# Gram products of a DLRM tower: one product per sample on a quarter of the array instead of one per pair of samples on half of it

### What is the reference?

```python
e = jnp.stack([tbl_0[ids[:, 0]], ..., tbl_38[ids[:, 38]]], axis=1)   # 512 x 39 x 64
gram = jnp.einsum('bfd,bgd->bfg', e, e)
row, col = jnp.triu_indices(39, k=1)
z = gram[:, row, col]                                                # 512 x 741
h = jnp.concatenate([z, dense_ctx], axis=1)                          # 512 x 757
h = jnp.maximum(h @ W_top1 + b_top1, 0.0)                            # 512
h = jnp.maximum(h @ W_top2 + b_top2, 0.0)                            # 256
y = h @ W_top3
```

### Which lines change?

`GW`, the width of a pair, is gone. Each sample has a product of its own, 39 columns against 39; the two samples of a pair write to partitions 0 to 38 and 64 to 102 of the same bank, and with the two halves of the contraction partitions four products fall on four different quarters of the array. A bank now takes 39 columns per pair instead of 78, so a half of a tile is evicted in three batches of 11, 11 and 10 pairs in place of six. The gram buffers of all four tiles, half as wide, lie in `shared`; the repacks read the same number of bytes from other addresses. The 16 warm-up products write to the two `wide_ps` banks in place of `gram_ps`.

```diff
--- before.py
+++ after.py
@@ -9,11 +9,12 @@
 TILES = BATCH // TILE
 PAIRS = TILE // 2
 HALF = TILE // 2
-GW = 2 * FIELDS
 HALF_PAIRS = PAIRS // 2
-BATCH_PAIRS = [6, 6, 5, 5, 5, 5]
+COLUMN_TILE = 64
+GRAM_ROWS = COLUMN_TILE + FIELDS
+BATCH_PAIRS = [11, 11, 10]
 GRAM_BATCHES = len(BATCH_PAIRS)
-assert sum(BATCH_PAIRS) == HALF_PAIRS and max(BATCH_PAIRS) * GW <= 512
+assert sum(BATCH_PAIRS) == HALF_PAIRS and max(BATCH_PAIRS) * FIELDS <= 512
 DENSE = 16
 H1, H2 = 512, 256
 M1, M2 = H1 // 128, H2 // 128
@@ -170,8 +171,8 @@
 
 
         PARTS_WORDS, IDS_WORDS = RING * KC_MAX * PARTS_W, LOT_RING * LOT_MAX * BATCH
-        GRAM_WORDS = GW * PAIRS
-        shared = sb("shared", [128, max(PARTS_WORDS + IDS_WORDS, 2 * GRAM_WORDS)])
+        GRAM_WORDS = FIELDS * PAIRS
+        shared = sb("shared", [128, max(PARTS_WORDS + IDS_WORDS, TILES * GRAM_WORDS)])
         zT = sb("zT", [128, TILES, 2, CHUNKS, PAIRS])
         w1_sb = sb("w1_sb", [128, CHUNKS, H1])
         w2_sb = sb("w2_sb", [128, M1, H2])
@@ -189,9 +190,8 @@
 
         hot_words = sb("hot_words", [128, AHEAD * KC_MAX * BATCH // 2])
         hot = hot_words[0:TP, :].bitcast(bf16).rearrange("p (i k b) -> p i k b", i=AHEAD, k=KC_MAX)
-        gram_words = [shared[0:GW, GRAM_WORDS * t:GRAM_WORDS * (t + 1)] for t in range(2)]
-        gram_words += [hot_words[0:GW, 0:GRAM_WORDS], sb("last_gram", [GW, GRAM_WORDS])[:, :]]
-        grams = [words.rearrange("p (n j) -> p n j", n=GW) for words in gram_words]
+        grams = [shared[0:GRAM_ROWS, GRAM_WORDS * t:GRAM_WORDS * (t + 1)].rearrange("p (n j) -> p n j", n=FIELDS)
+                 for t in range(TILES)]
 
 
         parts_words = shared[0:TP, 0:PARTS_WORDS]
@@ -261,7 +261,7 @@
             for h in range(2):
                 eng.wait_ge(gram_out[h], GRAM_BATCHES * (t + 1))
             for at, rows, g0, n in blocks:
-                src = grams[t][FIELDS * s:FIELDS * s + rows, FIELDS * s + g0:FIELDS * s + g0 + n, :]
+                src = grams[t][COLUMN_TILE * s:COLUMN_TILE * s + rows, g0:g0 + n, :]
                 eng.dma_start(zT[at:at + rows, t, s, 0:n, :].rearrange("r c j -> r (c j)"),
                               src.rearrange("r c j -> r (c j)")).then_inc(done, 16)
 
@@ -363,7 +363,7 @@
             for q in range(GRAM_BATCHES):
                 pr = batch_pairs(q)
                 eng.wait_ge(gram_done[h], GRAM_BATCHES * t + q + 1)
-                src = gram_bank(GRAM_BATCHES * t + q, h)[0:GW, 0:GW * len(pr)].rearrange("r (j n) -> r n j", n=GW)
+                src = gram_bank(GRAM_BATCHES * t + q, h)[0:GRAM_ROWS, 0:FIELDS * len(pr)].rearrange("r (j n) -> r n j", n=FIELDS)
                 at = HALF_PAIRS * h + pr[0]
                 copy(grams[t][:, :, at:at + len(pr)], src).then_inc(gram_out[h], 1)
 
@@ -538,9 +538,12 @@
                         pe.wait_ge(h1_out, M1 * t)
                     for c, j in enumerate(batch_pairs(q)):
                         for h in range(2):
-                            pair = embT[DIM * h:DIM * h + DIM, t, GW * j:GW * (j + 1)]
-                            ins = nc.tensor.matmul(gram_bank(n, h)[0:GW, GW * c:GW * (c + 1)], pair, pair,
-                                                   start=True, stop=True)
+                            for s in range(2):
+                                at = FIELDS * (2 * j + s)
+                                sample = embT[DIM * h:DIM * h + DIM, t, at:at + FIELDS]
+                                ins = nc.tensor.matmul(gram_bank(n, h)[COLUMN_TILE * s:COLUMN_TILE * s + FIELDS,
+                                                                       FIELDS * c:FIELDS * (c + 1)], sample, sample,
+                                                       start=True, stop=True)
                             if j == batch_pairs(q)[-1]:
                                 ins.then_inc(gram_done[h], 1)
 
@@ -589,8 +592,8 @@
 
             pe.wait_ge(warm_zeros, 1)
             zero_words = h1[:, 0, :].bitcast(bf16)
-            for _ in range(WARM_PRODUCTS):
-                nc.tensor.matmul(gram_ps[0][:, 0:512], zero_words[:, 0:128], zero_words[:, 512:1024], start=True, stop=True)
+            for i in range(WARM_PRODUCTS):
+                nc.tensor.matmul(wide_ps[i % 2][:, :], zero_words[:, 0:128], zero_words[:, 512:1024], start=True, stop=True)
             for step in STEPS:
                 if step[0] == "hot":
                     look_up(step[1])
```

### What did one profiled run look like?

The page is one execution under the profiler, slowest core; times in us unless marked ns, Lnnn a source line. Parts: engine busy times, 40 slices in busy tenths (PEclk is TensorE's granted clock), DMA queues, the critical chain, the costliest instruction groups (busy, mean ns, idle before and its releaser), DMA issues.

```text
span 133.6 us, 4524 instructions
## 1 busy us (share of the span) xinstructions
PE 126.9 (95%) x1944; PEld 115.1 (86%) x1944; DVE 80.5 (60%) x173; ACT 69.2 (52%) x131; POOL 83.6 (63%) x90
## 2 busy tenths in 40 slices
PE   5999999999999999999999999589999999997993
PEld 2379999898999989989998998579999999757691
DVE  1799999999999999999600778580000245500000
ACT  4269387667959548458123777471222456412222
POOL 1677777778778888887777789778778500270000
PEclk9999999999999999999999999999999999999999
DMA  3898787857868683759945115233332100050000
GB/s 122 278 335 242 230 237 213 262 102 263 246 181 276 174 263 66 199 125 334 332 60 167 29 34 139 71 79 76 88 74 56 28 1 5 0 134 5 0 0 1
DMA packets 11890, 18.46 MB, mean 138 GB/s; under 512 B 3986, under 2 KB 5560, under 8 KB 11870
## 3 DMA queue, kind: packets, MB, share of 16 engines
q1 hardware_dynamic: 8866, 15.00, 35.8%
q0 software_dynamic: 2688, 2.81, 10.7%
q10 hardware_dynamic: 316, 0.36, 0.9%
HBM read 16.37 MB, written 0.00 MB: 123 GB/s over the span
## 4 chain that ended last, share of the span: by engine, by line
PE 90%; ACT 2%; DMA 2%; SPq 2%; issue 1%; DVE 1%
PE gram_ps L503 46%; PE wide_ps L563 19%; PE gram_ps L542 10%; PE gram_ps L593 5%; PE wide_ps L542 4%; PE turn_ps L522 3%; DMA zT<-last_gram 2%; SPq L265 2%; ACT embT L414 2%; PE gram_ps L577 1%; PE turn_ps L585 1%; DVE last_gram L368 0%; ACT hot_words L414 0%; DVE h L402 0%; ACT h L448 0%
## 5 line engine op out<-in xcount | busy, mean ns | idle before, releaser
L342 POOL DMA_INDIRECT emb<-tbl,idx x72 | 76.9, 1068 | 24.9 <-issue 21.6
L503 PE MATMUL gram_ps<-hot_words,shared 125*64 125x256 bf16 x1116 | 62.3, 273 | 0.0
L503 PEld LDWEIGHTS gram_ps<-hot_words,shared 125*64 125x64 bf16 x1116 | 60.4, 110 | 1.3 <-issue 0.7
L396 DVE TENSOR_SCALAR hot_words<-chunk_of 125x1024 bf16<-125x1024 f16 x93 | 34.6, 433 | 0.1
L433 ACT ACTIVATE chunk_of<-shared,first_row 125x512 f16<-125x512 int32 x41 | 26.8, 712 | 7.9 <-DMA shared<-ids_hot 7.7
L563 PEld LDWEIGHTS wide_ps<-zT,w_sb 128*128 128x128 f32 x224 | 25.5, 192 | 2.7 <-issue 1.5
L563 PE MATMUL wide_ps<-zT,w_sb 128*128 128x128 f32 x224 | 26.2, 276 | 1.4 <-ACT hot_words L414 0.7
L358 DVE COPY embT<-turn_ps 64x256 f32<-64x256 f32 (+1 forms) x12 | 4.5, 379 | 24.5 <-PE turn_ps L522 24.3
L414 ACT ACTIVATE embT<-turn_ps 64x256 f32<-64x256 f32 (+1 forms) x36 | 13.5, 375 | 9.0 <-PE turn_ps L522 8.4
L383 DVE TENSOR_TENSOR shared<-shared 125x512 f32<-125x512 f32 (+1 forms) x21 | 15.5, 736 | 2.7 <-DMA shared<-tbl 2.6
L441 ACT ACTIVATE h<-wide_ps,b_sb 128x128 f32<-128x128 f32 x16 | 5.9, 367 | 19.4 <-PE wide_ps L563 19.4
(11 more groups left out here) (28 smaller groups left out, 48.9 us busy)
## 6 DMA issues: line engine op xcount, KB each, us to landing
shared<-ids_hot SPq DMA_DIRECT2D x9, 512.0 KB, 5.1
shared<-tbl SPq DMA_DIRECT2D x12, 224.0 KB
shared<-tbl SPq DMA_DIRECT2D x9, 280.0 KB
w_sb<-w SPq DMA_DIRECT2D x7, 256.0 KB
emb<-tbl,idx POOLq DMA_INDIRECT x72, 2.5
shared<-ids_hot SPq DMA_DIRECT2D x2, 256.0 KB
w_sb<-w SPq DMA_DIRECT2D x1, 512.0 KB
shared<-tbl SPq DMA_DIRECT2D x12, 26.0 KB
```

The source lines that it names most:

```text
L342: pool.indirect_dma_start(out=emb[:, DIM * row:DIM * (row + 1)], out_offset=None, in_=tables[ORDER[GROUP_AT[k] + i]], in_offset=bass.Indir ...
L396: ins = nc.vector.tensor_scalar(hot[:, s % AHEAD, k:kc:kc // 2, :], chunk_of[:, s % AHEAD, :, :], float(k), None, ALU.is_equal)
L503: ins = nc.tensor.matmul(gram_ps[g % 2][DIM * h:DIM * h + DIM, at:at + 256].rearrange("d (t b) -> d t b", t=TILES), upper[:, i, a, k, :, 1 ...
```

### What were the times without the change?

| What | Before |
|---|---|
| time, median of 3 (lowest to highest) | 135.81 us (135.56 to 138.26) |
| profiled execution: its time, its span | 135.44 us, 133.6 us |
| TensorE products busy | 126.9 us (95%), 1944 instructions |
| TensorE weight loads busy | 115.1 us (86%), 1944 instructions |
| VectorE, ScalarE, GpSimd busy | 80.5, 69.2, 83.6 us |
| gram products (L542) | 352 + 160 instructions, mean 230 ns |
| gram evictions of tile 3, ScalarE (78x468, 78x390) | 0.56 us, 0.51 to 0.56 us |
| gram evictions of tile 3, VectorE (78x468, 78x390) | 0.64 us, 0.56 us |
| granted TensorE clock | full in every slice |
| DMA issue to landing, median: gathers | 2.5 us |

### Did it help?

New time over old: 1.059, so slower.

The kernel became slower: 144.99 us (median of 4 runs, 143.11 to 146.77) against 136.66 us for the kernel before (135.56 to 138.26), a ratio of 1.059 with a 95% interval of 1.041 to 1.078. The prediction was 134.5 us with a range of 132.9 to 137.0. The profiled execution of the changed kernel took 143.11 us with a span of 141.3 us; before they were 135.44 and 133.6 us.

The account below looks back on a forecast made before the run. TensorE was taken to bound the grams. With full overlap 135.8 - 1.5 (last gram) - 0.5 (earlier grams) = 133.8 us, with loads in series 135.6; weighed, with more issue cost, to 134.5 us, range 132.9 to 137.0.

Parts of the forecast that it names:

- What bounds the grams: Grams before the change: TensorE is the limit, 64 products of a tile in 4.69 us, 36.6 ns for each of 128 records.
- The array's share: Gram products on four quarters: if all overlap, a record costs 8.7 ns plus some 4 ns of issue.
- The doubt over weight loads in one row half: Gram weight loads: if two of one row half can't overlap, 17.5 ns a record, a tile stays at 4.5 us.
- 3.2 us a tile: Grams: 256 records of 39 columns with full overlap take 3.2 us a tile, 1.5 us less.
- The other side: Grams: small instructions bound by issue, 22 ns a record, 5.6 us a tile, 139.6 us; slower by over 2%: 0.20.
- Off the path for gains: Three earlier grams: last gather, issued at 105.07, limits their gain to about 1 us; repacks probably leave 0.5 us.
- The evictions: Gram evictions: halved in number, 1.6 us per engine and tile; only the last, about 0.56 us, is on the path.

### Why was the prediction wrong?

**The main cause.** The change doubles TensorE's instructions in the grams, from 256 to 512 per tile, and they run faster than they can be brought in. In four places TensorE stops for 1.1 to 2.1 us, 6.6 us in all, until the next 16 KB of instructions is there. With one-record bfloat16 products on the same quarters, 256 instructions a tile, the kernel took 133.19 us; with each of these products issued twice, 512 a tile and nothing else changed, it took 145.64 us, as the changed kernel did with 144.99 us. The array work of the repeats is worth 5.2 us at most of these 12.45 us.

**What bounds the grams: right for the old kernel, not carried over.** I took TensorE for the limit at 36.6 ns a record, from the array's work. That is 256 instructions in 4.69 us, 18.3 ns each. Restarts behind a pause were 4.08 us apart for 254 instructions, 16.1 ns each. The kernel before thus used them barely slower than they came. This margin of about a tenth could not be seen in its profile, since nothing paused.

**The array's share: right in kind, a little too careful in size.** I expected four products on four quarters to overlap, at 8.7 ns plus 4 ns a record. The trace shows 11.2 ns in gram 3 (144 records in 1.61 us) as long as there are instructions. Grams 0 and 1 were slower even apart from their pauses: 13.54 us less 5.09 us of pauses is 8.45 us for 512 records, 16.5 ns each, only 0.7 us below the 9.12 us before. Why they don't reach the pace of gram 3 is not settled. The doubt over weight loads in one row half fell: they would have held a record at 17.5 ns. The Trainium skill, page "TensorE: Matmul & The Clock Gate", section "Wait — 56ns, not 53.3ns?", says that matmuls never start less than about 25 ns apart however small they are. The 11.2 ns here are less than half of that, with four quarters in use, so it is no floor for a packed stream.

**The step that failed: 3.2 us a tile.** I multiplied 256 records by a cost per record and took it for granted that the instructions would be at hand. Gram 3, the one that lies wholly on the path, took 4.35 us instead of the 3.2 I forecast, against 4.64 before: 0.3 us won instead of 1.5, because one pause of 1.51 us fell into it; without the pause it would be 2.84 us. Grams 0 and 1 together took 13.5 us, where the forecast comes to 6.4 us and the kernel before took 9.1.

**The other side: named, with the wrong mechanism and size.** My case for slower was a cost of issue of 22 ns for each record, 5.6 us a tile, 139.6 us in all. The loss isn't a cost per instruction; the first 432 instructions of gram 0 ran without a stop, 216 records in 3.5 us, and then came the stops. Two tiles back to back hurt most (+4.4 us), and the last tile, which follows slow layer 1 products, hardly at all. I had no term for the supply and gave the slower side only 0.20.

**Off the path for gains, on it for losses.** I expected the earlier tiles to bring little, since the last gather is issued at 105.07 us. For a gain that bound would have held: the last gather was issued at 105.10 us in the changed kernel, and the run with 256 instructions a tile, whose TensorE was ahead, waited up to 2.0 us for gathers. But a loss has no such bound. TensorE had no slack, so the 4.4 and 2.3 us of the early grams came through in full.

**The clock: missed.** The granted clock, full throughout before, was at the lower level, 1.2 GHz, through gram 2 and into layer 1. That cost layer 1 of tiles 0 and 1 1.4 us (14.17 against 12.75 us for the same 112 records) and the turns some 0.4 us. It is a second loss, not the first: grams 0 and 1 had lost 4.4 us mostly at a full clock, and in the run with bfloat16 products and 256 instructions a tile the clock fell too, layer 1 of tiles 0 and 1 took 14.94 us, and the kernel still took 133.19 us. Much of gram 2's 2.3 us probably goes with the clock as well: one pause of 0.28 us stands in it, while its 256 records kept TensorE busy for 6.50 us, against 8.35 us for the 512 of grams 0 and 1. No run separates the two. With products of 78 streamed columns in the changed kernel layer 1 went back to 12.74 us while the time was 145.64 us, but there grams 2 and 3 took 2.3 and 0.8 us more, so that run does not price the clock. Nor is it settled what lets the clock fall: in the changed kernel it fell at 83.2 us, behind two pauses; with bfloat16 products and 256 instructions a tile it fell at 77.0 us, as the first pause began; and with two small products ahead of each product of the kernel before it fell in gram 2, though grams 0 and 1 had no pause.

**The evictions: right.** Half as many, 1.6 us a tile on ScalarE and 1.8 us on VectorE, and only the last one, 0.57 us, on the path as before.

### What carries over to other kernels?

Count the instructions a stretch issues per microsecond, and not only the work in them. In grams 0 and 1 of this kernel TensorE got 256 instructions (128 product records with their loads) per 3.9 to 4.2 us. A stretch that uses a block up sooner stops at its end until the next one is there; where that is depends on where the block began: the first stop came after 432 instructions in gram 0 and after 302 in gram 3. Splitting work to fill the array pays only while the pieces stay above that pace, so before splitting an fp32 product, which is four instructions, look at how far its stretch is from 16 ns an instruction. In the profile the sign was idle time before TensorE put down to "issue", after equal counts of records, with a transfer on the instruction queue some 2.5 us ahead of each restart.

### What did the runs show of the hardware that was not expected?

- TensorE emptied its store of instructions: the first stop came after 216, 214, 216 and 216 gram records in four kernels with three kinds of product, and in gram 3 after 151 records in the three of them with 512 instructions a tile, so the place goes by count and not by time or work.
- Packed quarter products in fp32 ran at 11.2 ns a record in gram 3, faster than the 12.7 ns forecast.
- Two bfloat16 products of 66 weight columns and 2 streamed columns ahead of each gram product made a pair of products take 244 ns instead of 143 ns (15.64 and 9.12 us over 64 pairs), 102 ns for four of them; why they are so dear was not looked into.
- The clock fell to its lower level in a run in which TensorE's products showed no pause in grams 0 and 1 (gram 2 at 0.54), and was low for a much shorter time where the products streamed 78 columns (gram 2 at 0.83) than where they streamed 39 (0.50). With one-record bfloat16 products of 39 columns it fell 3.6 us into the grams, as the first pause began.
